# First layer of a graph network with experts: node rows, gate and scatter in one pass

### Which function is being tuned?

```
e = edge_attr @ W_edge;  msg = x[src] * e
agg = segment_sum(msg, dst)
h = relu(agg @ W_rel + b_rel + x @ W_root)
h = batchnorm(h) * gamma + beta
x1 = x_in + h + x @ W_res                 # x = layernorm(x_in)

t = layernorm(x1)                         # the second block: 8 experts, 2 per node
_, idx = top_k(t @ Wg + bg, 2)
h = gelu(t @ W1[e] + b1[e])               # 256 -> 512
y = h @ W2[e] + b2[e]                     # 512 -> 256, summed over the node's two experts
x2 = x1 + y
```

### Which lines change?

`finish_graph` goes; its work becomes the class `FirstRows`, whose steps run ahead of the gate's steps in the same instruction streams, 7 steps earlier for the same tile. The rows of x1 are written straight into the tile from which they are normalised in place and scattered, so they are not loaded again; they are still stored to HBM for the combine. The standard deviations are now taken tile by tile. SBUF room comes from three held groups in place of four, from buffers two deep, and from placing the expert weights in the tiles of h and xn; their loads are therefore issued once all rows have read those tiles. The pieces of the choice are packed into fewer steps. In `experts` 24 groups of units are spread over the 106 chunks, and none is left beside `m0`.

```diff
+CHOICE = ((0,), (1, 2), (3,), (), (4, 5), (), ())
+COUNTED = 3
+class FirstRows:
+    LAG, KEPT = 7, 8
...
+    def tables_free(self, act):
+        act.wait_ge(self.scaled, TILES)
+        act.sem_inc(self.passed, 1)
+        act.wait_ge(self.residual, TILES)
+        act.sem_inc(self.passed, 1)
...
+    def tensor_step(self, pe, s):
+        t = s
+        if t < TILES:
+            if t >= 2:
+                pe.wait_ge(self.summed, t - 1)
+            for m in range(KD):
+                for k in range(KD):
+                    last = nc.tensor.matmul(self.pr[t % 2][:, m], self.w_res[:, k, m * P:(m + 1) * P], self.xn_t[:, k, t * P:(t + 1) * P],
+                                            start=k == 0, stop=k == KD - 1)
+            last.then_inc(self.residual, 1)
+        t = s - 2
...
+                last = nc.tensor.transpose(self.po[t % 2][:, k], self.zb[:, t % 2, k], self.ident[:])
...
+    def vector_step(self, dve, s, claim):
+        t = s - 1
...
+            nc.vector.tensor_tensor(self.zb[:, t % 2], self.za[:, t % 2], self.pr[t % 2][:], ALU.add).then_inc(self.summed, 1)
+        t = s - 3
...
+            nc.vector.tensor_tensor(claim(t), self.x[:, t % SLOT], self.po[t % 2][:].rearrange("p k n -> p (k n)"),
+                                    ALU.add).then_inc(self.added, 1)
+        t = s - 4
...
+            nc.vector.bn_stats(self.st[:, t % 4], claim(t, False)).then_inc(self.stats, 1)
+        t = s - 5
...
+            nc.vector.bn_aggr(self.mv[:, t], self.st[:, t % 4]).then_inc(self.moments, 1)
+        t = s - 7
+        if 0 <= t < TILES:
+            dve.wait_ge(self.root, t + 1)
+            nc.vector.reciprocal(self.rs[:, t:t + 1], self.sd[:, t:t + 1]).then_inc(self.inverse, 1)
+    def ready(self, dve, t):
+        dve.wait_ge(self.inverse, t + 1)
+        dve.wait_ge(self.stored[t % self.KEPT], (t // self.KEPT) * 16 + 16)
...
 @phase (gate_dispatch)
+        groups_held = 3 if front is not None and not whole else HELD // GROUP
+        deep = 2 if hidden_layer else SLOT
...
             def body(at, s):
+                if front is not None:
+                    front.vector_step(dve, s + lag, claim)
                 if now := at(1):
...
-                if s >= 4 + GROUP and g < GROUPS and piece < PIECES_OF and s < TILES + 4:
-                    select(g, piece)
+                if s >= 4 + GROUP and g < GROUPS and s < TILES + 4:
+                    for n in CHOICE[piece]:
+                        select(g, n)
...
-                n, rest = divmod(s - LATE, 3)
+                n, rest = divmod(s - LATE, 3) if front is None else (s + lag - (TILES + 1), 0)
                 if n >= 0 and not rest and n < len(late):
+                    if front is not None and n == 0:
+                        front.tables_free(act)
                     act.dma_start(*late[n]).then_inc(fetched, 16)
...
 class Spread:
+    def chunk(self, pool, c, chunks):
+        total = self.groups * UNITS
+        for k in range(c * total // chunks, (c + 1) * total // chunks):
+            self.unit(pool, k)
...
 experts:
-                        units.step(pool, n)
+                        units.chunk(pool, n, chunks)
...
 program:
-            finish_graph(c, "o0", a["x"], agg_t, scale, shift, xn_t, w["w_res"], ident, mv, rows["x1"],
-                         beside=lambda b: scatter.part(b, "o0", 6))
-            gate_dispatch(c, "g0", rows["x1"], mv, eps, ident, consts, wg0, bg0, TOP0, CHUNKS0, xs[0], rows_id, expert, starts,
-                          late=late)
+            gate_dispatch(c, "g0", None, mv, eps, ident, consts, wg0, bg0, TOP0, CHUNKS0, xs[0], rows_id, expert, starts, late=late,
+                          rows_from=lambda inner: FirstRows(c, inner, "o0", a["x"], agg_t, scale, shift, xn_t, w["w_res"], (w["w_rel"], w["w_root"]), ident, mv, eps, rows["x1"]))
-                    units=Spread(scatter, "x0u", CHUNKS0 // UNITS))
+                    units=Spread(scatter, "x0u", SORTS))
-            rows_pass(c, "m0", rows["x1"], in_order, None, TOP0, x_out=rows["x2"], norm=(eps, dinv, rows["y2"], None, None, agg), in_order=True,
-                      beside=lambda b: scatter.part(b, "m0", SORTS))
+            rows_pass(c, "m0", rows["x1"], in_order, None, TOP0, x_out=rows["x2"], norm=(eps, dinv, rows["y2"], None, None, agg), in_order=True)
```

More of the change, by code:

```diff
@@ L388, in finish_graph @@
 @phase
[L389 to L495, removed]
@@ L498, in second_graph @@
-@phase
 def second_graph(c, name, x_in, agg, dinv_b, w, b, w1, b1, w2, b2_row, ident, mv, x_out):
@@ L657, in _, with __init__, sync_step, scalar_step @@
             straight(pe, TILES, 3, body)
+class FirstRows:
+    LAG, KEPT = 7, 8
+    def __init__(self, c, ctx, name, x_in, h_t, scale, shift, xn_t, w_res, spare, ident, mv, eps, x_out):
+        self.c, self.x_in, self.h_t, self.scale, self.shift = c, x_in, h_t, scale, shift
+        self.xn_t, self.w_res, self.ident, self.mv, self.eps, self.x_out = xn_t, w_res, ident, mv, eps, x_out
+        self.x = c.sb(ctx, name + "_x", [P, SLOT, D], FP32)
+        self.za, self.zb = (tile[:].rearrange("p u (k n) -> p u k n", n=P) for tile in spare)
+        self.st = c.sb(ctx, name + "_st", [P, 4, 6], FP32)
+        self.sd = c.sb(ctx, name + "_sd", [P, TILES], FP32)
+        self.rs = c.sb(ctx, name + "_rs", [P, TILES], FP32)
+        self.pr = [c.ps(ctx, f"{name}_pr{u}", [P, KD, P]) for u in range(2)]
+        self.po = [c.ps(ctx, f"{name}_po{u}", [P, KD, P]) for u in range(2)]
+        self.loaded = [c.sem(f"{name}_loaded{u}") for u in range(SLOT)]
+        self.stored = [c.sem(f"{name}_stored{u}") for u in range(self.KEPT)]
+        self.scaled = c.sem(name + "_scaled")
+        self.residual = c.sem(name + "_residual")
+        self.summed = c.sem(name + "_summed")
+        self.turned = c.sem(name + "_turned")
+        self.added = c.sem(name + "_added")
+        self.stats = c.sem(name + "_stats")
+        self.moments = c.sem(name + "_moments")
+        self.root = c.sem(name + "_root")
+        self.inverse = c.sem(name + "_inverse")
+        self.passed = c.sem(name + "_passed")
+    def sync_step(self, sp, s):
+        if s < TILES:
+            if s >= SLOT:
+                sp.wait_ge(self.added, s - (SLOT - 1))
+            sp.dma_start(self.x[:, s % SLOT], tile_rows(self.x_in, s)).then_inc(self.loaded[s % SLOT], 16)
+    def scalar_step(self, act, s, own):
+        nc = self.c.nc
+        t = s
+        if t < TILES:
+            if t >= 2:
+                act.wait_ge(self.summed, t - 1)
+                act.sem_inc(self.passed, 1)
+            for m in range(KD):
+                last = nc.scalar.activation(self.za[:, t % 2, m], self.h_t[:, m, t * P:(t + 1) * P], ACT.Identity,
+                                            bias=self.shift[:, m:m + 1], scale=self.scale[:, m:m + 1])
+            last.then_inc(self.scaled, 1)
+        t = s - 4
+        if 0 <= t < TILES:
+            act.wait_ge(self.added, t + 1)
+            act.sem_inc(self.passed, 1)
+            act.dma_start(tile_rows(self.x_out, t), own(t)).then_inc(self.stored[t % self.KEPT], 16)
+        t = s - 6
+        if 0 <= t < TILES:
+            act.wait_ge(self.moments, t + 1)
+            act.sem_inc(self.passed, 1)
+            nc.scalar.activation(self.sd[:, t:t + 1], self.mv[:, t, 1:2], ACT.Sqrt, bias=self.eps[:, 0:1]).then_inc(self.root, 1)
+    def tables_free(self, act):
+        act.wait_ge(self.scaled, TILES)
+        act.sem_inc(self.passed, 1)
+        act.wait_ge(self.residual, TILES)
+        act.sem_inc(self.passed, 1)
+    def scalar_finish(self, act):
+        for u in range(self.KEPT):
+            act.wait_ge(self.stored[u], 16 * ((TILES + self.KEPT - 1 - u) // self.KEPT))
+    def tensor_start(self, pe):
+        pass
+    def tensor_step(self, pe, s):
+        nc = self.c.nc
+        t = s
+        if t < TILES:
+            if t >= 2:
+                pe.wait_ge(self.summed, t - 1)
+            for m in range(KD):
+                for k in range(KD):
[3 more added lines that the diff above has]
+        t = s - 2
+        if 0 <= t < TILES:
+            pe.wait_ge(self.summed, t + 1)
+            if t >= 2:
+                pe.wait_ge(self.added, t - 1)
+            for k in range(KD):
+                last = nc.tensor.transpose(self.po[t % 2][:, k], self.zb[:, t % 2, k], self.ident[:])
+            last.then_inc(self.turned, 1)
+    def vector_start(self, dve):
+        pass
+    def vector_step(self, dve, s, claim):
+        nc = self.c.nc
+        t = s - 1
+        if 0 <= t < TILES:
+            dve.wait_ge(self.scaled, t + 1)
+            dve.wait_ge(self.residual, t + 1)
+            if t >= 2:
+                dve.wait_ge(self.turned, t - 1)
+            nc.vector.tensor_tensor(self.zb[:, t % 2], self.za[:, t % 2], self.pr[t % 2][:], ALU.add).then_inc(self.summed, 1)
+        t = s - 3
+        if 0 <= t < TILES:
+            dve.wait_ge(self.loaded[t % SLOT], (t // SLOT) * 16 + 16)
```

(166 more changed lines are left out.)

21 lines of the change are left out of this document (14 added, 7 removed).

### What did one profiled run look like?

One profiled execution on the slowest core, in us unless ns is written; L12 is line 12 of the kernel. 1 busy time (PEld: TensorE's weight loads), 2 busy tenths in 40 slices (PEclk: granted clock), 3 DMA queues, 4 the chain that ended last, 5 costly groups with the idle time before them and its releaser, 6 DMA issues. The chain is left out here.

```text
span 4314.6 us, 77176 instructions
## 1 busy us (share of the span) xinstructions
PE 3291.4 (76%) x18935; PEld 2528.7 (59%) x18936; DVE 2391.3 (55%) x5998; ACT 897.5 (21%) x2636; POOL 2290.8 (53%) x2253
## 2 busy tenths in 40 slices
PE   5378787878788885699951666666666699978999
PEld 5245454545454475699940444444444389978998
DVE  6677787878887374577764444444444362222222
ACT  0123233333333151122210000000000024432332
POOL 0177777777776447444452777777777600120111
PEclk9689898989899975899975777777777699989999
DMA  2644444454544175222247333333333532321221
GB/s 100 204 126 128 130 128 132 127 133 127 134 129 113 64 209 193 62 65 63 63 150 257 106 105 106 106 106 106 106 106 106 93 116 92 109 89 53 55 55 45
DMA packets 448051, 485.07 MB, mean 112 GB/s; under 512 B 184553, under 2 KB 360730, under 8 KB 447066
## 3 DMA queue, kind: packets, MB, share of 16 engines
q0 software_dynamic: 106192, 274.75, 21.5%
q1 hardware_dynamic: 218352, 107.07, 9.9%
q10 hardware_dynamic: 123290, 100.72, 7.8%
HBM read 388.51 MB, written 93.76 MB: 112 GB/s over the span
## 5 line engine op out<-in xcount | busy, mean ns | idle before, releaser
L1763 POOL DMA_INDIRECT e_rows<-xn,e_rec x832 | 917.8, 1103 | 474.7 <-DMA e_rec<-rec 240.5
L1844 PE MATMUL e_pa<-e_rows,e_pick 128*128 x1928 | 712.8, 526 | 516.7 <-DVE e_pick L1788 507.3
L1763 POOL DMA_INDIRECT e_rows<-y,e_rec x868 | 823.4, 949 | 356.1 <-issue 212.9
L1844 PEld LDWEIGHTS e_pa<-e_rows,e_pick 128*128 128x128 f32 x1928 | 461.2, 259 | 767.9 <-issue 697.1
L1844 PE MATMUL e_pa<-e_msg,e_pick 128*128 128x256 f32 x1856 | 582.6, 440 | 203.0 <-DVE e_msg L1784 201.6
L1844 PEld LDWEIGHTS e_pa<-e_msg,e_pick 128*128 128x128 f32 x1856 | 346.7, 208 | 413.7 <-DVE e_msg L1784 243.7
L1788 DVE TENSOR_SCALAR e_pick<-node_ids,e_rec 128x128 f32 x964 | 296.1, 372 | 474.9 <-SPq L1719 265.7
L2244 PE MATMUL x_po<-w,x_ht 128*128 x1744 | 403.1, 379 | 0.0
L952 POOL DMA_INDIRECT xs<-g_rows,g_place x147 | 141.6, 963 | 456.3 <-DVE g_place L797 374.4
L1541 ACT ACTIVATE so_pick_lo<-iota,so_minus_lo 128x128 bf16<-128x128 f32 x832 | 249.8, 388 | 613.0 <-PE so_py L1556 435.5
L1833 PE MATMUL e_pe<-w_edge,e_attr 64*128 64x256 f32 x1856 | 355.1, 462 | 2.1 <-DVE so_moved L1090 2.1
(11 more groups left out here) (305 smaller groups left out, 4825.5 us busy)
## 6 DMA issues: line engine op xcount, KB each, us to landing
e_attr<-in_attr_pairs ACTq DMA_DIRECT2D x464, 64.0 KB
x_x<-xs SPq DMA_DIRECT2D x56, 258.0 KB
e_rows<-y,e_rec POOLq DMA_INDIRECT x868, 2.7
x_x<-xs SPq DMA_DIRECT2D x106, 130.0 KB
so_ids<-ids_src ACTq DMA_DIRECT2D x64, 208.0 KB
e_rows<-xn,e_rec POOLq DMA_INDIRECT x832
m_r<-ys SPq DMA_DIRECT2D x14, 896.0 KB
w<-in_L_ffn_Wd ACTq DMA_DIRECT2D x8, 1024.0 KB, 5.4
```

Of the source, the lines that this page charges most:

```text
L1763: pool.indirect_dma_start(out=rows[:, u, k], out_offset=None, in_=table, in_offset=bass.IndirectOffsetOnAxis(ap=rb[:, u, k, row_word:row_w ...
L1844: last = nc.tensor.matmul(pa[u % 2][:, 0:D], pick[:, u % 2, k], moving, start=k == 0, stop=k == PAIR - 1)
```

### What were the times without the change?

| | us | share |
|---|---|---|
| time, median of 3 | 4315.94 | |
| the profiled execution: its time | 4316.41 | |
| its span in the profile | 4314.6 | |
| TensorE matmul busy | 3291.4 | 76% |
| VectorE busy | 2391.3 | 55% |
| GpSimd busy | 2290.8 | 53% |
| ScalarE busy | 897.5 | 21% |

### Faster or slower?

Change in run time: +0.52%.

The kernel after takes 4340.43 us (median of 5 runs, 4337.07 to 4342.55) against 4317.37 us for the kernel before beside it: a ratio of 1.0052, with a 95% interval from 1.0038 to 1.0067. It is 23 us slower where 4280 us was forecast. The profiled execution took 4339.05 us, with a span of 4337.2 us.

What follows compares the result with a forecast made beforehand. VectorE was to bound the joint pass: 137 us of work, 150 at 91% duty, plus a 41 us tail and about 10 for start-up and last choice, 201 us against 241; with 4 us allowed for weights, 4280 us, range 4258 to 4315.

Steps and rivals of the forecast that it cites:

- the break: Between the row pass and the gate pass: joining them into one pass was to take this gap away.
- the second read: Gate pass: the node rows are read again there; one joint pass was to take this read away.
- the late queue: GpSimd's 98 scatters, from 1609.4 us at 960 ns each plus about 0.3 us issue, worked off long after gating ends.
- the stretch: From the first node row at 1516 us to the first expert chunk at 1757 us: 241 us, forecast to become 201.
- the bound becomes VectorE: Joint pass: VectorE needs 54.65 us for rows, about 73 for gating, about 10 for single reciprocals: 137 us.
- 91% duty: Joint pass: VectorE's 137 us of work was to take 150 us at the duty of the heavy windows.
- in place of 41: Tail after the last choice: 14 scatters (18 us), 8 tail scatters (10), landing and change of phase (13).
- The scatters begin some 30 us into the stretch: Joint pass: GpSimd's scatters were to start this early, taking away most of their late queue.
- The strongest way to the other side: Joint pass at clock 0.50 throughout: TensorE needs 208 us, stretch 255, total 4330 us; chance of slower 0.10.
- The weights fetched late cost 4 us: End of the row work: about 11 MB of expert weights, fetched once all rows are formed; 4 us allowed.
- The unit scatters in the chunks are free: Expert chunks: 63 moved unit scatters add about 66 us to GpSimd's 221 of 473, at no cost.
- the 240 GB/s: Late weight fetch: rate of today's windows, shared with the scatters, at which about 11 MB end at about the same time.

### Why was the prediction wrong?

The main cause of the measured outcome is the ring of held rows, cut from four groups to three while each tile came to be held longer. In the joint pass a row of x1 is written straight into the held rows, 5 steps before it is normalised, and its buffer is free only after its group has been placed and scattered. VectorE therefore stood still four times for 17.7 us, 70.6 us in all, and GpSimd stood still in between, four times for 17.7 to 19.5 us. With a fourth group given back (in the memory of a table that lies unused in this phase), and the rest of the change as it is, the kernel took 4275.9 us in place of 4340.4, and VectorE's wait was 5.7 us. The forecast of 4280 us was thus near the time of a kernel with a fourth group, which the change did not have, and near it in part by luck, as the first point below shows.

- **The end of the break, of the second read and of the late queue would shorten the stretch from 241 to 201 us.** Measured: 266.5 us. The step that failed is "the bound becomes VectorE", 137 us of work at a 91% duty. The work was nearly right: VectorE was busy for 128.5 us in the stretch. The duty (busy time as a share of the time) was not, because the sum treated VectorE and GpSimd as two engines that run side by side, and never asked when a buffer that VectorE writes comes free. The 91% was also misread: in the window in which the kernel before forms its rows it is TensorE's share (58.06 of 64 us), and VectorE's is 85% (54.65), at which the same sum gives about 4290 us. With four groups held the stretch measured 201.2 us, which is the forecast's figure, but its parts are not: the last places were ready after 146 us in place of 160, and 55 us followed them in place of 41, because 21 scatters rather than 14 were still to be made and the first rows of the chunks came 4 us later. That these two misses cancel is luck, and there GpSimd's queue ended last, not VectorE.
- **The scatters begin some 30 us into the stretch.** They began at 1556.1 us, 42 us in, and with four groups held as late. An early start was worth nothing here, since the scatters of each group then waited for the next places.
- **One reduced buffer.** The diff cut the groups held to three; the forecast did not mention it. It alone costs: in the kernel before, with nothing else changed, three groups took 4333.6 us against 4317.9, with VectorE waiting 11.4 us for each of four groups. Putting only the rows of x1 into a tile of their own, so that the claim on the ring comes 5 steps later, took the changed kernel to 4290.2 us, with waits of 5.8 us.
- **The strongest way to the other side was the clock: 0.50 throughout, a stretch of 255 us.** The stretch did come out about as long, for another reason. The granted clock was 0.96 until the first scatter and 0.70 over the 143 us of turns, the stalls included; with the stalls gone it was 0.95 over the 64 us in which the rest of the rows were formed. It was a consequence. The Trainium skill tells of this under "TensorE: Matmul & The Clock Gate", section "HAM oscillation — how this bites in real kernels": an array that is made to wait inside a loop falls back to half rate and starts its next block of work slow. The trace agrees: after VectorE's 17.7 us wait that ended at 1683.7 us, in which TensorE stood still too, eight residual matmuls took 2.06 us together, where at the full clock, near 1620 us, they took 1.15 (timeline of the kernel after: start, duration, what).

```profile
1620.26 1.15 PE L629 MATMUL o_pr<-xn_t,w_res 128*128 128x128 f32 x8
...
1686.29 2.06 PE L629 MATMUL o_pr<-xn_t,w_res 128*128 128x128 f32 x8
```

- **The weights fetched late cost 4 us.** About that much was lost, but not to the shared bandwidth for which it was allowed. The burst ran at 384 GB/s from 1712 to 1737 us, while GpSimd's scatters went on until 1766. The issue of one of the loads took 8.18 us of ScalarE's queue, though, where none took more than 0.65 us in the kernel before; ScalarE's standard deviation behind it came late, VectorE waited 5.73 us for it, and GpSimd 3.45 us for the places. No run issues the loads from another queue, so this price is read from the trace and not tested.
- **The unit scatters in the chunks are free.** This held: from the first chunk to the end the kernel needed 2556.9 us, against 2556.8, with GpSimd busy for 282 us of the first 472 in place of 221 of 473. Moved alone they made the kernel before 6 us faster (4311.5 us against 4317.9), with an interval that reaches almost to no change.

### What carries over to other kernels?

When two passes become one, list every ring of buffers and count, in steps, from the claim to the release; the ring must hold that many tiles plus those that pass while the slow consumer drains one group. Here it is 19 steps from claim to places, and 20 us from the places to the landing of the last of the group's 14 scatters (1591.97 to 1612.01 us); with steps of 2.2 us (49 residual products in 107 us with four groups held) that asks for 19 + 20 / 2.2, about 28 tiles; 28 left 5.7 us of waiting, and 21 made two engines take turns. A claim that comes between the places of one group and those of the next is the sign to look for; if memory is short, claim later (50 us of the 64 came back that way) before cutting the ring.

### What was unexpected in the hardware's numbers?

After each stall TensorE worked at the lower clock for 6 to 9 us and was then granted the full clock again. Windows of the kernel after, behind the wait that ended at 1612.01 us (from and to, length, busy us of TensorE, its weight loads, VectorE, ScalarE and GpSimd, granted clock, DMA share, GB/s):

```profile
1612.00:1614.00 2.00, 1.40 (x6) 0.85 (x6) 1.99 (x9) 0.68 (x3) 0.00 (x0) 0.50 0.25 62
...
1616.00:1618.00 2.00, 2.00 (x12) 2.00 (x11) 1.20 (x6) 1.51 (x5) 0.00 (x0) 0.50 0.41 132
1618.00:1620.00 2.00, 2.00 (x15) 2.00 (x15) 1.88 (x17) 0.00 (x0) 0.00 (x0) 0.75 0.13 45
1620.00:1622.00 2.00, 1.99 (x19) 1.78 (x17) 2.00 (x9) 1.60 (x5) 0.00 (x0) 1.00 0.20 46
```

It cost little. From the end of one wait to the next places, 6 steps took 16.9 us (1575.08 to 1591.97) and in the next turn 15.9; in the kernel with four groups the same 6 steps took 14.8 us without a stall (1593.68 to 1608.52), at a granted clock of 1.00. So 1 to 2 us of a turn of 36 may be the clock's, and the wait itself is 17.7.

The burst of weights reached 384 GB/s beside the scatters, 386 in the kernel with four groups, against the 240 GB/s from which the forecast had sized it. What it cost came from its issue, up to 8.18 us for one load on ScalarE's queue. Why an issue takes 0.4 us in the kernel before and so much longer here stays open. There the loads were issued 3 to 12 us apart; here they follow each other closely at the end of the row work.
